# Graph sums given precedence of half a microsecond in the order of a merged graph and attention stage

## The diff under test

Each stream's next step gets the time at which it could begin, and the lowest time wins, with earlier streams of the list `ahead, sums, mixing, main` kept on a near tie. The change takes 0.5 us off the time of a step of the stream `sums`, which holds `hot`, `sum`, `agg` and `take`. Only the choice is altered; the instructions and their waits are made from the list as before.

```diff
-HOP, GATHER, LANDING = 0.1, 6.25, 2.5
+HOP, GATHER, LANDING, SUMS_AHEAD = 0.1, 6.25, 2.5, 0.5
...
             at = max(at, free["pe"])
+            if stream is sums:
+
+                at -= SUMS_AHEAD
             if best is None or at < best[0] - 0.05:
                 best = (at, ready, stream)
```

## What the kernel has to compute

```python
def _L0_gnn_ref(x, src, dst, etypes, basis, comp, loop_weight, bias_param):
    W = jnp.einsum('rb,bio->rio', comp, basis)
    H = jnp.einsum('ni,rio->nro', x, W)
    msg = H[src, etypes]
    agg = jax.ops.segment_sum(msg, dst, num_segments=N_NODES)
    return agg + x @ loop_weight + bias_param
...
xn = _layernorm(x, axis=-1)
x = x + _L0_gnn_ref(xn, src, dst, edge_type_8, ...) + _L0_mix_ref(xn[None], ...)[0]
x = x + _L0_ffn_ref(_layernorm(x, axis=-1)[None], ...)[0]
```

```python
scores = jnp.einsum('bhtd,bhsd->bhts', q, k) / jnp.sqrt(jnp.float32(HD))
scores = jnp.where(causal[None, None], scores, jnp.float32(-1e+30))
att = jax.nn.softmax(scores, axis=-1)
y = jnp.einsum('bhts,bhsd->bhtd', att, v).transpose(0, 2, 1, 3).reshape(Bx, Tx, Cx)
```

## Baseline

| what | value |
|---|---|
| median of 3 runs | 1730.1 us (1729.51 to 1733.52) |
| the profiled execution's own time | 1730.86 us |
| its span | 1729.1 us |
| its mean granted TensorE clock | 0.909 |
| TensorE busy | 1414.4 us, 82% of the span |
| VectorE busy | 830.1 us, 48% |
| GpSimd busy | 799.2 us, 46% |
| ScalarE busy | 392.5 us, 23% |

### One profiled run, no edit

The page is one execution under the profiler, slowest core; times in us unless marked ns, Lnnn a source line. Parts: engine busy times, 40 slices in busy tenths (PEclk is TensorE's granted clock), DMA queues, the critical chain, the costliest instruction groups (busy, mean ns, idle before and its releaser), DMA issues. The chain is left out here.

```text
span 1729.1 us, 24537 instructions
## 1 busy us (share of the span) xinstructions
PE 1414.4 (82%) x8020; PEld 1150.9 (67%) x8020; DVE 830.1 (48%) x2159; ACT 392.5 (23%) x925; POOL 799.2 (46%) x736
## 2 busy tenths in 40 slices
PE   2886888688878898899997999799960999999950
PEld 1666777676766677677786555455540999999950
DVE  5775444544455557556565545445422333333323
ACT  2330110011001211122210333133321333333320
POOL 2303777777777777776776004000103233343026
PEclk9898998898889999999998889789975999999985
DMA  6102433333433343333332012000005322221114
GB/s 210 49 1 80 121 106 110 102 104 104 110 103 100 99 118 106 102 101 102 104 101 83 1 58 71 0 1 25 25 1 200 112 91 92 88 88 44 38 61 138
DMA packets 87546, 144.80 MB, mean 84 GB/s; under 512 B 32856, under 2 KB 62432, under 8 KB 86400
## 3 DMA queue, kind: packets, MB, share of 16 engines
q0 software_dynamic: 34992, 109.92, 21.4%
q1 hardware_dynamic: 44656, 25.78, 5.1%
q10 hardware_dynamic: 7776, 7.50, 1.4%
HBM read 122.49 MB, written 20.65 MB: 83 GB/s over the span
## 5 line engine op out<-in xcount | busy, mean ns | idle before, releaser
L829 POOL DMA_INDIRECT nodes_rows<-xn_rows,nodes_slot x605 | 596.5, 986 | 275.7 <-issue 173.6
L974 PE MATMUL spans_psum_sum<-spans_hot,nodes_rows 128*128 128x128 f32 x2500 | 326.0, 289 | 54.5 <-DMA nodes_rows<-xn_rows,nodes_slot 44.2
L974 PEld LDWEIGHTS spans_psum_sum<-spans_hot,nodes_rows 128*128 128x128 f32 x2500 | 313.0, 203 | 74.8 <-DMA nodes_rows<-xn_rows,nodes_slot 53.8
L1119 PE MATMUL spans_psum_y<-spans_probs,spans_v 128*65 128x512 f32 x480 | 229.7, 561 | 3.9 <-ACT spans_y_T L916 2.6
L907 ACT ACTIVATE spans_probs<-spans_psum_score 128x512 f32<-128x512 f32 x240 | 129.8, 543 | 299.6 <-PE spans_psum_score L1108 212.0
L1339 DVE TENSOR_REDUCE spans_neg<-spans_psum_max 128x1 f32<-128x512 f32 (+2 forms) x240 | 140.6, 620 | 57.9 <-PE spans_psum_max L1086 37.7
L1107 PE MATMUL spans_psum_score<-spans_q_both,spans_k_hi 128*128 128x512 f32 x240 | 147.2, 613 | 8.8 <-ACT spans_q_max L911 8.8
L840 POOL DMA_INDIRECT expert_rows<-nodes_rows,kept_slot_of x32 | 31.6, 986 | 248.5 <-DVE kept_slot_of L1412 148.1
L1204 DVE TENSOR_TENSOR nodes_totals<-nodes_totals,spans_psum_sum 128x256 f32 x125 | 52.7, 422 | 187.3 <-PE spans_psum_sum L974 184.9
L1613 PE MATMUL experts_psum_up<-experts_w_hi,experts_x_hi 128*128 x376 | 128.9, 343 | 1.2 <-DVE experts_x_lo L1691 1.2
L1086 PE MATMUL spans_psum_max<-spans_k_hi,spans_q_both 128*128 128x512 f32 (+2 forms) x240 | 114.2, 530 | 15.2 <-DVE spans_neg L1339 12.3
(11 more groups left out here) (249 smaller groups left out, 2494.2 us busy)
## 6 DMA issues: line engine op xcount, KB each, us to landing
experts_raw<-expert_weights POOLq DMA_DIRECT2D x8, 2132.0 KB, 9.0
nodes_rows<-xn_rows,nodes_slot POOLq DMA_INDIRECT x625, 2.8
experts_x_row<-expert_rows SPq DMA_DIRECT2D x47, 128.0 KB, 2.1
result_rows<-experts_y_row SPq DMA_DIRECT2D x47, 128.0 KB, 1.7
xn_rows<-kept_q_all SPq DMA_DIRECT2D x4, 640.0 KB, 3.9
out<-kept_residual SPq DMA_DIRECT2D x19, 128.0 KB
token_rows<-spans_late_h ACTq DMA_DIRECT2D x4, 512.0 KB, 3.2
nodes_slot<-src_T SPq DMA_DIRECT2D x125, 2.5 KB, 1.8
```

What stands on the lines that cost most here:

```text
L829: pool.indirect_dma_start(out=rows[:, s, e, :], out_offset=None, in_=keep["xn_rows"], in_offset=bass.IndirectOffsetOnAxis(ap=slots[s][:, e ...
L974: ins = nc.tensor.matmul(p_sum[:, k * P:(k + 1) * P], rows[:, s, e, k * P:(k + 1) * P], hot[:, g % 2, e, :, :].rearrange("p b w -> p (b w) ...
L1119: nc.tensor.matmul(p_y[0:HD + 1, start:BANK], v[:, m % NKV, i, :], probs[:, i % 2, start:BANK], start=i == 0, stop=i == span_steps(j) - 1) ...
```

## Timing with the edit

Run time went up by 7.1%.

The changed kernel takes 1853.15 us (median of 4 runs, 1850.12 to 1857.29) against 1731.81 us for the kernel before in the same comparison (1729.51 to 1734.27): 7.05% slower, a ratio of 1.0705 with a 95% interval of 1.0683 to 1.0726. The profiled span is 1848.3 us against 1729.1 us.

The account below looks back on a forecast made before the run. The prediction took gathers to set the pace early in the span stage and TensorE to be full from 800 us on. Savings of 5 + 2 less 3 made 4 us, from 1730.1 to about 1726 us, range 1714 to 1738.

Parts of the forecast that it names:

- TensorE's waits for gathered rows: Span stage after 700 us: some 50 sums each wait a few hundredths longer, about 3 us lost together.
- The strongest way to the other side: Late sums: row landing estimated too early, TensorE stands nearly 0.5 us at most of 50; 1745 us; slower overall 0.23.
- another step fills TensorE: Span stage after 700 us: TensorE is full, 49.02 of 50 us from 800, so only the early share counts.
- the starts of spans: Where spans begin: takings of tiles done sooner save 2 us more.
- TensorE's idle time in the kernel before: Early span stage: TensorE busy only 36.97 us in 300 to 350, 35.87 in 450 to 500, because rows had not arrived.
- A step that held in sign and was worth nothing: GpSimd's waits for sums up to 700 us: sooner sums free ring buffers, saving 5 of 7.3 us.
- The rival of a wrong pace: List's gather pace: a follow-up's rival that TensorE reaches sums too soon; corrected, 1730 to 1750 us; no chance given.

## Looking back

### Why the prediction was wrong

The forecast was 1726 us, 4 us faster; the kernel took 1853 us, 121 us slower, far above the range of 1714 to 1738.

**The main cause.** GpSimd's gathers pace the sums, and the precedence hardly moves the last of them: the last gather began at 940.9 us before and at 941.1 us after. What it does move is attention, from under the gathers to behind them, since more steps of the sums stand ahead of it in the list that TensorE runs in order. By the last sum 65 of the 240 steps that make attention scores were done instead of 98. The part from the last sum to the end of attention grew from 321.5 to 446.2 us, and the part from the first sum to the last shrank by only 4 us; the difference, 121 us, is the whole loss. The control is the pair of kernels with four of five gathers left out, so that rows were always there. The changed order still left 447 us behind the last sum, against 319 in the order of before, but its sums then ended 74 us sooner, and the loss was 53 us instead of 121.

**What the 125 us behind the last sum are.** TensorE is busy there for 404.8 us instead of 300.5, and idle for 41.4 instead of 21.0. From the first sum to the last it was busy for 55.3 us less, though its sums took 24.5 us longer in all (350.5 against 326.0 us for the same 2500 products, at a mean granted clock of 0.92 in place of 0.95). So about 80 us of other work were moved, an estimate from these rows. The other 24 us of busy time go with the granted clock of 0.85 instead of 0.89, and 20 us are idle, in waits of attention's steps for VectorE and ScalarE (40.6 us of them instead of 20.3).

**The step that failed: TensorE's waits for gathered rows, put at 3 us.** The forecast had it that after 700 us "some 50 sums may each wait a few hundredths longer, about 3 us together", and put nothing for the time before 700. After 700 us the wait rose from 6.8 to 30.8 us, and up to 700 from 36.2 to 71.4; in all it rose from 44.2 to 105.0. The strongest way to the other side that the forecast named was of this kind, but took 20 us for it and stopped there: a wait was counted once, as idle time. Nor are the waits the whole loss: with rows always there 53 us of it were left.

**A step that was missing: precedence that costs no wait.** With the half microsecond given only to steps that could begin at once, TensorE waited 49.9 us for rows, nearly as before, and the kernel still took 1773.8 us, 43 us more. A step of the sums then goes ahead of a step on which a chain of projection, maxima, exponentials and products hangs, on other engines in turn. That the chain is held up shows in the third span, from its first statistics to its first scores: 66.2 us before, 91.9 after, and, with rows always there, 59.3 in the order of before and 78.6 in the changed one. The sums gain nothing by it, as the rows come no sooner. The forecast looked at which engine was full and took it that "another step fills TensorE". From 800 to 850 us the engine was busy for 49.02 us before and for 36.41 after. Of the 13.6 us of idle time 8.4 are waits of four sums for rows. The third span, whose scores ran from 730.7 us on before, was still in preparation, with its first scores at 883.6 us.

**A step with the wrong sign: the starts of spans.** Takings of tiles done sooner (the adding of a tile's sums to the residual) were to bring 2 us, as a span's attention needs four of them. The first statistics of a span's tiles ran at 310.2 us before and at 323.3 after, the first scores at 367.4 and 411.1. These steps are in a stream that lost its ties to the sums. From the third span on it is not the tiles that are late: the last tile of the third span was taken at 647.8 us, before at 650.6, but its statistics ran at 791.7 us, before at 664.5.

**A reading that was half right: TensorE's idle time in the kernel before.** The forecast put it down to rows that had not arrived. From 300 to 350 us 6.5 of 13.0 us were waits for rows, from 450 to 500 us 6.8 of 14.1; most of the rest were waits for VectorE.

**A step that held in sign and was worth nothing.** GpSimd did wait less for sums, 8.5 us instead of 20.9. Up to 700 us it was 4.9 instead of 7.3, so 2.4 us where the forecast took 5, and the last gather was not sooner for it.

**The rival of a wrong pace.** The list reckons 6.25 us for the five gathers of a group and the trace shows 6.53. With 6.52 in the list, and 2.8 us instead of 2.5 to landing, the kernel took 1816.6 us: 37 of the 121 us hang on it, 85 do not.

**Order on TensorE.** In the changed kernel TensorE stood for 4.80 us at a sum while an attention step behind it had its last operand at 876.97 us; the sum ran from 878.55 us, and the step began at 882.28. The Trainium skill, "PSUM — Partial Sum Buffer", section "Engine vs sequencer instructions", says that VectorE's, ScalarE's and GpSimd's queues are strict FIFO and that matmuls start and complete in program order. The trace agrees for TensorE, with that step 5.3 us behind its operand.

**What stays open.** With precedence for the target matrices alone, which are VectorE's work, the kernel took 1799.5 us, where 1790 at most had been expected. How the loss divides among matrix, sum and taking was not measured further, nor which of the attention's steps is held up most. The order of before was not run with the true pace of gathers.

### What to carry to other kernels

When a paced supply (here gathers) sets the end of a stretch, giving its consumers precedence gains nothing once they keep up; ask how much other work is done by the time the supply ends, and count that in the trace before and after. A small bias changes a greedy list in many places, so the cost of a tie is not the tie's own length but what then hangs behind it. The list's builder keeps a clock of its own, from its assumed durations: for TensorE it ended at 1114.1 us for the list before and at 1211.8 us for the changed one, 98 us later, so that the direction could have been read where the list is made. With precedence only where a step can begin at once it ended at 1150.5, for the target matrices alone at 1156.9, and only where a step cannot begin yet at 1188.7, the order in which their measured times stand (1773.8, 1799.5 and 1826.4 us).

### What the runs showed of the hardware

In the changed kernel slow products followed a gap on TensorE. After a wait of 3.46 us for rows the twenty products of a sum took 3.34 us, and the granted clock of the stretch from 825 to 830 us was 0.69, so part of it ran at the lower of the two levels, 1.2 GHz; from 830 to 835 us it was 0.97 again. Busy time by stretches of the changed kernel, then granted clock, DMA share and GB/s:

```profile
820.00:825.00 5.00, 1.97 (x18) 1.73 (x17) 4.60 (x13) 1.57 (x4) 3.95 (x4) 1.00 0.31 87
825.00:830.00 5.00, 4.57 (x28) 4.57 (x28) 1.67 (x5) 0.00 (x0) 3.77 (x4) 0.69 0.38 105
830.00:835.00 5.00, 5.00 (x41) 4.88 (x41) 0.81 (x2) 0.66 (x2) 3.92 (x4) 0.97 0.38 103
```

In the timeline of the same kernel another sum, with no wait ahead of it, took 2.39 us; the one with the wait stands below it:

```profile
814.87 2.39 PE L977 MATMUL spans_psum_sum<-spans_hot,nodes_rows 128*128 128x128 f32 x20
...
825.43 3.34 PE L977 MATMUL spans_psum_sum<-spans_hot,nodes_rows 128*128 128x128 f32 x20 [3.46 <-DMA nodes_rows<-xn_rows,nodes_slot]
```

So here the wait cost its length and about 1 us more in the sum behind it. The Trainium skill, "TensorE: Matmul & The Clock Gate", section "What's actually happening", puts it so: "the default state is throttled, and activity releases the throttle." These rows agree: the fall came after the gap and the clock was back while the products ran on.
